# Gate, pool and control of a sparsified convolution block: the order of ScalarE's sums, of one spread on TensorE, and logits by transposes

## The chip, the cores and the metric

One core of a Trainium2 chip runs the kernel. The metric is the device time of one execution in microseconds, the median of the runs; less is better. The engines are called PE (TensorE), DVE (VectorE), ACT (ScalarE), POOL (GpSimd) and SP (SyncE, which only issues transfers here).

## The reference

For each of 32 samples x of 512 channels by 56 x 56 pixels (fp32), with two 512 x 512 weights:

```
x0 = x
x = group_norm(x, 32 groups)
x = relu(x)
x = where(max(x over pixels) - mean(x over pixels) < 0.5, 0, x)
bb = 1 - exp(-abs(max(x over channels) - mean(x over channels)))
x = bb * x
x_max = max(x over pixels)
pooled = mean(x over pixels)
control1 = sigmoid(pooled @ W1.T)
control3 = relu(pooled @ W3.T);  control3 = where(control3 < 1, 1.2, control3)
out = x0 + where(x < control1 * control3 * x_max, 0, x)
```

## The kernel before, in words

A sample is four tiles of 128 channels by 3136 pixels, of 1.6 MB each, in three rotating sets of buffers (`xs`). Tiles 0 and 1 are worked on in place; tiles 2 and 3 have their result in `rs`, in two sets. All engines run a program written out by hand, in the order of their code, and wait for each other by semaphores; there is no scheduler. The samples are pipelined: while sample s is gated, sample s+1 is loaded, measured and normalized, and the control of sample s-1 is finished.

PE does, for a sample s, in this order (the loop at L400): thirteen *turns* (`turn(s, i)`, L281), each of which transposes two blocks of 128 pixels of all four tiles into PSUM, eight transposes (the last one has four), so that DVE can reduce over the channels; between turns 1 and 3 the control of sample s-1 (`control_products` L365, `control_logits` L376), the means over channels (`mean_rows_of`, `turn_means`) and the pixel sums of sample s+1 (`sum_x`, L328); then four *spreads* (`spread(s, g)`, L310), which broadcast the gate bb of a group of pixels over 128 partitions into `ps_gate`; at the end some matmuls that nobody reads (`keep_clock`, L322) and the count of channels that fail the peak test (`count_fails`, L359). The turns use two PSUM buffers in turn, so turn i waits until DVE has reduced turn i-2 (`t_read`).

ACT's loop (L525) squares the tiles of sample s+1 with a sum (`square_tile`), copies PE's rows (`copy_control`, `copy_mean_rows`, `copy_means`), computes bb for the four groups of pixels (`gate_values(s, g)`, L490, three small instructions that wait for DVE's difference), normalizes the tiles of sample s+1 (`relu(s+1, t)`, L475; tiles 2 and 3 also wait for POOL's additions of an earlier sample), and sums the gated pixels (`pool_sum(s, j, t)`, L500: j = 0 is groups 0 and 1, 1536 columns; j = 1 and 2 are groups 2 and 3; each waits for DVE's gate of that tile). `pooled_ready` counts these sums.

DVE's loop (L712) reduces the turns (`block_max`, L653), takes the differences of maximum and mean (`differ`, L663), multiplies the tiles by the spread gate with a maximum (`gate(s, g, t)`, L669, waits for the spread of the group at t = 0), computes the peak test of the next sample (`peaks`, `margins`, `find_fails`), reads PE's count (`read_count`, L621) and branches on it (`settle_channels`; its end is `r_final`, on which PE's next turn 0 waits), and for sample s-1 the logits and the threshold (`control_sums` L682, `threshold`) and the last masking (`keep_tile`, L703). POOL adds the kept x back: it issues accumulating loads for tiles 0 and 1, and adds tiles 2 and 3 itself, after the small arithmetic of the group norm (`affine`). SP stores what is added and reloads the buffers, in a fixed order (L255 to L270); a reload waits for the store of its half tile.

The logits: PE's products leave six rows of partial sums for each of the two weights in `rows` (three parts by two accumulators). `control_logits` multiplies each of four column blocks of that copy by `row_part`, a matrix of zeros and ones with two columns, which sums the six rows of a weight into one column; DVE copies the resulting 128 x 8.

Of the kernel before, what the change touches and what calls it, by code (L numbers as in the profile page):

```python
# [8 lines left out]
ALU = mybir.AluOpType  # L9
ACT = mybir.ActivationFunctionType  # L10
AX = mybir.AxisListType

P = 128
# [32 lines left out]
def gated_sparsifier(nc, x, w1, w3, out):  # L46
    B, C, H, W = x.shape
# [23 lines left out]
    with ExitStack() as ctx:  # L71
        def sb(name, shape, dt=F32):
            return ctx.enter_context(nc.sbuf_tensor(name, shape, dt))
# [20 lines left out]
        sel = sb("sel", [P, T, 32])  # L94
        chan_avg = sb("chan_avg", [P, 63])
        row_pick = sb("row_pick", [P, NM])
        row_part = sb("row_part", [P, 2])
        ones = sb("ones", [P, 1])
        half_neg = sb("half_neg", [P, T])
        squares = sb("squares", [P, T + 2])  # L100
# [37 lines left out]
        ps_mean_rows = ps_gate[:, 0, 512:512 + MEAN_ROW]  # L138
        ps_count = small0[0:1, P:P + 1]
        ps_group = small1[:, 0:2 * T].rearrange("p (a t) -> p a t", t=T)  # L140
        ps_logits = small1[:, 8:8 + 2 * T]
        ps_control = ps_logits.rearrange("p (m o) -> p m o", o=T)
        ps_means = small0[:, P + 4:P + 4 + NM * MEAN_COLS].rearrange("p (i j) -> p i j", j=NM)
        mean_in_place = max_and_mean[:, :, :].rearrange("p (j i) c -> p i j c", i=MEAN_COLS)[:, :, :, 1]
        ps_rowsum = ps_gate[:, 1, 0:XCHUNK]
# [134 lines left out]
        def _(pe):  # L280
# [95 lines left out]
            def control_logits(s):  # L376
                pe.wait_ge(control_copied, s + 1)
                for o in range(T):
                    mm = pe.matmul(ps_control[:, :, o], control_sb[:, P * o:P * (o + 1)], row_part[:, :],  # L379
                                   start=True, stop=True)  # L380
                mm.then_inc(logits_mm, 1)

            pe.wait_ge(consts_ready, 1)
# [16 lines left out]
            for s in range(B):  # L400
                pe.wait_ge(r_final, s + 1)
                turn(s, 0)
                turn(s, 1)
                if s > 0:
                    control_products(s - 1, range(0, 2))
                turn(s, 2)
                if s > 0:
                    control_products(s - 1, range(2, T))
                    control_logits(s - 1)
                mean_rows_of(s)  # L410
                if s + 1 < B:
                    sum_x(s + 1, range(0, 2))
                turn_means(s)
                if s + 1 < B:
                    sum_x(s + 1, range(2, T))
                turn(s, 3)
                if s + 1 < B:
                    group_stats(s + 1)
                turn(s, 4)
                spread(s, 0)  # L420
                turn(s, 5)
                turn(s, 6)
                turn(s, 7)
                turn(s, 8)
                spread(s, 1)
                turn(s, 9)
                turn(s, 10)
                turn(s, 11)
                turn(s, 12)
                spread(s, 2)  # L430
                keep_clock(s, 2)
                spread(s, 3)
                if s + 1 < B:
                    keep_clock(s, 2)
                    count_fails(s + 1)
                    keep_clock(s, 1)
# [4 lines left out]
        def _(act):  # L441
# [83 lines left out]
            for s in range(B):  # L525
                has_next = s + 1 < B
                if has_next:
                    square_piece(s + 1, 0)
                if s > 0:
                    copy_control(s - 1)  # L530
                if has_next:
                    square_piece(s + 1, 1)
                if s > 0:
                    control_exp(s - 1)
                if has_next:
                    square_piece(s + 1, 2)
                    square_tile(s + 1, 1)
                    square_tile(s + 1, 2)
                copy_mean_rows(s)
                if has_next:  # L540
                    square_tile(s + 1, 3)
                copy_means(s)
                if has_next:
                    row_means(s + 1)
                gate_values(s, 0)
                if has_next:
                    copy_group(s + 1)
                    relu(s + 1, RELU_ORDER[0])
                gate_values(s, 1)
                if has_next:  # L550
                    relu(s + 1, RELU_ORDER[1])
                    relu(s + 1, RELU_ORDER[2])
                gate_values(s, 2)
                for t in range(3):
                    pool_sum(s, 0, t)
                gate_values(s, 3)
                if has_next:
                    relu(s + 1, RELU_ORDER[3])
                pool_sum(s, 0, 3)
                for j in range(1, NS):  # L560
                    for t in range(T):
                        pool_sum(s, j, t)
# [4 lines left out]
        def _(dve):  # L567
# [12 lines left out]
            dve.wait_ge(ident_ready, 1)  # L580
            dve.tensor_reduce(row_tile[:, :], ident[:, :].rearrange("p (k t g) -> p t k g", k=4, t=T), AX.XY,
                              ALU.add)
            dve.tensor_reduce(row_part[:, :], ident[:, :].rearrange("p (a m r) -> p m a r", a=2, m=2)[:, :, :, 0:NS],
                              AX.XY, ALU.add)
            dve.tensor_reduce(row_pick[:, :], ident[:, :].rearrange("p (k r) -> p r k", k=4)[:, 0:NM, :], AX.X,
                              ALU.add)
            dve.tensor_reduce(row_group[:, :], ident[:, :].rearrange("p (a g) -> p g a", g=8), AX.X, ALU.add)
# [93 lines left out]

            def control_sums(s):  # L682
                dve.wait_ge(logits_mm, s + 1)
                dve.tensor_copy(logits[:, :], ps_logits).then_inc(logits_ready, 1)
                dve.wait_ge(logits_ready, s + 1)
                dve.scalar_tensor_tensor(c3_high[:, :], logits[:, T:2 * T], CONTROL_FLOOR,
                                         logits[:, T:2 * T], ALU.is_ge, ALU.mult)
# [140 lines left out]
```

## Time and profile before

| | |
|---|---|
| runs, median of 3 (lowest to highest) | 1658.56 us (1657.56 to 1660.86) |
| the profiled execution, its own time | 1656.85 us |
| its span, first to last instruction | 1655.1 us |
| busy in the span: DVE / PE / ACT / POOL | 1464.5 / 1368.8 / 1346.1 / 604.5 us |
| mean granted clock of PE | 0.951 |
| DMA: moved, mean rate | 517.66 MB, 313 GB/s |

In the profile a row of the timeline gives the start, the duration, the engine and line, what it writes and reads, and in brackets how long the engine was idle just before and what released it. A step is the time from one sample to the next. A busy engine is not at its peak: PE's matmuls overlap, and their ends are modelled.

### The profile page before, as it was taken

The page shows a single profiled execution, that of the slowest core. Times are in us where ns is not written, and L with a number is a line of the kernel's source. Part 1 is how long each engine was busy: PE and PEld are TensorE (multiplying, and loading weights), DVE is VectorE, ACT ScalarE, POOL GpSimd, SP SyncE. Part 2 cuts the span into 40 slices and gives each one's busy share as a digit, 9 for nine tenths or more (in the row PEclk, how much of TensorE's full clock was granted, in tenths as well). Part 3 has the DMA queues.
Part 4 walks back from the last instruction along what each step waited for, and adds up shares of the span by engine and source line. Part 5 has one row for each costly group of instructions (what it writes and reads, how often), then busy time and mean ns, then how long its engine had stood idle before and what let it go on. Part 6 is the DMA issues. An engine that isn't in the chain of part 4 may idle for free.

```text
span 1655.1 us, 26670 instructions
## 1 busy us (share of the span) xinstructions
PE 1368.8 (83%) x10266; PEld 862.9 (52%) x10266; DVE 1464.5 (88%) x2192; ACT 1346.1 (81%) x2049; POOL 604.5 (37%) x414
## 2 busy tenths in 40 slices
PE   3798888888888889888889888889888888988861
PEld 1554555555555555455555455555555555545550
DVE  2599999989989999999999989999999999999997
ACT  6788988888988888888888888888898888888831
POOL 0032444432344442334442244443234444233440
PEclk8899999999999999999999999999999999999995
DMA  9349999999999999999999999999999999999973
GB/s 393 125 101 340 350 344 313 313 313 327 350 354 305 310 318 318 350 356 319 312 319 310 344 349 334 314 318 311 334 349 349 312 312 318 320 348 357 311 236 158
DMA packets 93345, 517.66 MB, mean 313 GB/s; under 512 B 10272, under 2 KB 10272, under 8 KB 93216
## 3 DMA queue, kind: packets, MB, share of 16 engines
q1 hardware_dynamic: 75360, 416.38, 62.5%
q0 software_dynamic: 17856, 99.56, 30.8%
q8 instruction: 81, 1.33, 0.3%
q14 instruction: 48, 0.39, 0.1%
HBM read 310.38 MB, written 205.52 MB: 312 GB/s over the span
## 4 chain that ended last, share of the span: by engine, by line
ACT 35%; DVE 30%; PE 29%; issue 4%; DMA 1%; DVEq 0%; SPq 0%; ACTq 0%
ACT junk L447 14%; DVE max_and_mean L657 13%; ACT rs L504 8%; PE ps_turn L288 8%; DVE xs L674 7%; PE ps_gate L337 6%; ACT rs L479 6%; DVE rs L674 6%; PE ps_gate L370 5%; ACT xs L504 4%; PE ps_gate L318 3%; PE ps_gate L379 2%; PE ps_gate L306 2%; ACT rows L508 1%; ACT rows L484 1%
## 5 line engine op out<-in xcount | busy, mean ns | idle before, releaser
L657 DVE TENSOR_REDUCE max_and_mean<-ps_turn 128x2 f32<-128x1024 f32 x384 | 462.4, 1218 | 34.3 <-PE ps_turn L288 32.7
L288 PE MATMUL ps_turn<-ident,xs 128*128 128x128 f32 (+1 forms) x1600 | 330.9, 290 | 147.6 <-DVE max_and_mean L657 125.6
L806 POOL TENSOR_TENSOR xs<-xs,rs 128x1568 f32<-128x1568 f32 x124 | 433.6, 3535 | 1.9 <-DVE rs L705 1.9
L797 POOL DMA_DIRECT2D xs<-in_x x124 | 111.6, 968 | 871.5 <-DVE xs L705 775.4
L447 ACT ACTIVATE junk<-xs 128x784 fp8e4<-128x784 f32 (+2 forms) x192 | 372.0, 1938 | 10.2 <-DMA xs<-in_x 2.5
L288 PEld LDWEIGHTS ps_turn<-ident,xs 128*128 128x128 f32 (+1 forms) x1600 | 191.6, 145 | 263.3 <-DVE max_and_mean L657 193.4
L288 PE MATMUL ps_turn<-ident,rs 128*128 128x128 f32 (+1 forms) x1600 | 318.3, 282 | 0.0
L674 DVE CUSTOM_DVE_ANT_0 xs<-xs,ps_gate 128x768 f32<-128x768 f32 (+1 forms) x256 | 243.7, 961 | 36.4 <-issue 36.4
L479 ACT ACTIVATE xs<-xs,shift,rstd 128x3136 f32<-128x3136 f32 x64 | 191.9, 2998 | 78.1 <-POOL shift L789 72.1
L318 PE MATMUL ps_gate<-ident,bb 128*128 128x128 f32 (+1 forms) x1600 | 229.8, 298 | 22.0 <-DVE ymax_parts L674 18.3
L318 PEld LDWEIGHTS ps_gate<-ident,bb 128*128 128x128 f32 (+1 forms) x1600 | 216.1, 211 | 51.5 <-DVE ymax_parts L674 42.2
L674 DVE CUSTOM_DVE_ANT_0 rs<-rs,ps_gate 128x768 f32<-128x768 f32 (+1 forms) x256 | 239.1, 961 | 0.0
L504 ACT ACTIVATE xs<-xs 128x1536 f32<-128x1536 f32 (+2 forms) x192 | 204.1, 1064 | 23.5 <-DVE ymax_parts L674 23.3
L705 DVE SCALAR_TENSOR_TENSOR rs<-rs,thres 128x3136 f32<-128x3136 f32 x64 | 222.5, 3477 | 0.2 <-issue 0.2
L705 DVE SCALAR_TENSOR_TENSOR xs<-xs,thres 128x3136 f32<-128x3136 f32 x64 | 220.3, 3482 | 1.1
L337 PE MATMUL ps_gate<-xs,sel 128*32 128x448 f32 x1792 | 206.0, 544 | 12.6 <-DMA xs<-in_x 12.6
L504 ACT ACTIVATE rs<-rs 128x1536 f32<-128x1536 f32 (+2 forms) x192 | 203.8, 1062 | 13.7 <-DVE ymax_parts L674 13.7
L288 PEld LDWEIGHTS ps_turn<-ident,rs 128*128 128x128 f32 (+1 forms) x1600 | 207.1, 145 | 1.5
L479 ACT ACTIVATE rs<-xs,shift,rstd 128x3136 f32<-128x3136 f32 x64 | 191.7, 2995 | 8.8 <-POOL xs L806 8.7
L325 PE MATMUL ps_turn<-wt,ident 128*128 128x512 f32 x314 | 161.2, 628 | 0.3
L337 PEld LDWEIGHTS ps_gate<-xs,sel 128*32 128x32 f32 x1792 | 62.6, 110 | 110.9 <-issue 110.3
L298 PE MATMUL ps_gate<-xs,chan_avg 128*32 128x512 f32 (+1 forms) x896 | 115.9, 542 | 0.0
(83 smaller groups left out, 1159.2 us busy)
## 6 DMA issues: line engine op xcount, KB each, us to landing
xs<-in_x SPq DMA_DIRECT2D x260, 784.0 KB, 14.0
out<-xs SPq DMA_DIRECT2D x256, 784.0 KB, 8.7
xs<-in_x POOLq DMA_DIRECT2D x124, 784.0 KB, 11.0
rs<-in_L_conv_W SPq DMA_DIRECT2D x2, 1024.0 KB, 17.7
```

Source lines behind the costliest of these rows:

```text
L288: mm = pe.transpose(ps_turn[0:w, n % 2, b - 2 * i, P * t:P * (t + 1)], r_tile(s, t)[:, P * b:P * b + w], ident[:, :])
L298: mm = pe.matmul(ps_mean_rows[32 * k:32 * k + 32, 0:w], chan_avg[:, 31 - j:63 - j], r_tile(s, t)[:, MEAN_ROW * j:MEAN_ROW * j + w], start= ...
L318: mm = pe.matmul(ps_gate[:, g % 2, first:first + w], bb[0:w, b:b + 1].to_broadcast([w, P]), ident[0:w, 0:w], start=True, stop=True)
L325: pe.matmul(ps_turn[:, NT * (s + 1) % 2, 0, :], ident[:, :], wt[:, 0, 0, :], start=True, stop=True, skip_group_check=True)
L337: mm = pe.matmul(ps_rowsum[32 * k:32 * k + 32, :], sel[:, t, :], x_tile(s, t)[:, XCHUNK * c:XCHUNK * (c + 1)], start=(q < 4), stop=(q >= N ...
L447: junk_step.step(act.activation(junk[:, cols], x_tile(s, t)[:, cols], ACT.Square, scale=float(HW) ** -0.5, accum_out=squares[:, part:part ...
L479: act.activation(r_tile(s, t), x_tile(s, t), ACT.Relu, bias=shift[:, t:t + 1], scale=rstd[:, t:t + 1], accum_out=rsum[:, t:t + 1]).then_in ...
L504: act.activation(y, y, ACT.Identity, accum_out=pooled[:, t, j:j + 1]).then_inc(pooled_ready, 1)
L657: ins = dve.tensor_reduce(max_and_mean[:, 2 * i:2 * i + 2, 0], ps_turn[:, n % 2, :, :], AX.X, ALU.max)
L674: dve.tensor_tensor_reduce(out=y, in0=y, in1=ps_gate[:, g % 2, 0:n], scale=1.0, scalar=0.0, op0=ALU.mult, op1=ALU.max, accum_out=ymax_part ...
L705: dve.scalar_tensor_tensor(r, r, thres[:, t:t + 1], r, ALU.is_ge, ALU.mult).then_inc(kept, 1)
L806: pool.tensor_tensor(o, o, half(r_tile(s - 1, t), h), ALU.add).then_inc(added, 1)
```

## The change

1. On ACT, in each sample, the sums of tiles 0 and 1 over groups 0 and 1 stand ahead of the last relu of the next sample as before, but the gate values of group 3 and the sum of tile 2 now stand behind it.
2. On PE the spread of group 0 stands behind turn 6 and no longer behind turn 4.
3. The logits are made by four transposes of the copied rows (128 x 128 each) into the upper half of `ps_gate`'s second part, and DVE sums the six columns of each weight out of PSUM (48 values to 8 per partition) where it copied 8. The constant `row_part` and the reduction that built it go.

```
-        row_part = sb("row_part", [P, 2])
...
-        ps_logits = small1[:, 8:8 + 2 * T]
-        ps_control = ps_logits.rearrange("p (m o) -> p m o", o=T)
+        ps_rows_turned = ps_gate[:, 1, 512:512 + C]
+        ps_logit_parts = ps_rows_turned.rearrange("p (o k m r) -> p m o k r", o=T, k=2, m=2)[:, :, :, :, 0:NS]
...
-                    mm = pe.matmul(ps_control[:, :, o], control_sb[:, P * o:P * (o + 1)], row_part[:, :],
-                                   start=True, stop=True)
+                    mm = pe.transpose(ps_rows_turned[:, P * o:P * (o + 1)], control_sb[:, P * o:P * (o + 1)],
+                                      ident[:, :])
...
                 turn(s, 4)
-                spread(s, 0)
                 turn(s, 5)
                 turn(s, 6)
+                spread(s, 0)
                 turn(s, 7)
...
                 gate_values(s, 2)
-                for t in range(3):
-                    pool_sum(s, 0, t)
-                gate_values(s, 3)
+                pool_sum(s, 0, 0)
+                pool_sum(s, 0, 1)
                 if has_next:
                     relu(s + 1, RELU_ORDER[3])
+                gate_values(s, 3)
+                pool_sum(s, 0, 2)
                 pool_sum(s, 0, 3)
...
-                dve.tensor_copy(logits[:, :], ps_logits).then_inc(logits_ready, 1)
+                dve.tensor_reduce(logits[:, :].rearrange("p (m o) -> p m o", m=2), ps_logit_parts, AX.XY, ALU.add
+                                  ).then_inc(logits_ready, 1)
```

PE, from the sums of group statistics on (L354 writes `ps_gate` from `squares`; L288 is a turn, L318 a spread; the second listing's line numbers are one less). Before, turn 4 and the spread of group 0:

```order
L354 MATMUL ps_gate<-squares,group_avg 128x1 x2
L288 MATMUL ps_turn<-ident,xs 128x128 x2
L288 MATMUL ps_turn<-ident,rs 128x128 x2
L288 MATMUL ps_turn<-ident,xs 128x128 x2
L288 MATMUL ps_turn<-ident,rs 128x128 x2
L318 MATMUL ps_gate<-ident,bb 128x128 x6
```

Of the change, the same place from turn 5 on (turn 4 stands just ahead):

```order
L287 MATMUL ps_turn<-ident,xs 128x128 x2
L287 MATMUL ps_turn<-ident,rs 128x128 x2
L287 MATMUL ps_turn<-ident,xs 128x128 x2
L287 MATMUL ps_turn<-ident,rs 128x128 x2
L287 MATMUL ps_turn<-ident,xs 128x128 x2
L287 MATMUL ps_turn<-ident,rs 128x128 x2
L287 MATMUL ps_turn<-ident,xs 128x128 x2
L287 MATMUL ps_turn<-ident,rs 128x128 x2
L317 MATMUL ps_gate<-ident,bb 128x128 x6
```

The six matmuls of the spread (two instructions each) have moved behind turns 5 and 6.

ACT, from the gate values of group 2 (128x6) to the first sums of group 2 (128x768). Before:

```order
L497 ACTIVATE bb<-absd,ones 128x6
L504 ACTIVATE xs,pooled<-xs 128x1536 x2
L504 ACTIVATE rs,pooled<-rs 128x1536
L493 ACTIVATE absd<-diff 128x7
L495 ACTIVATE absd<-absd 128x7
L497 ACTIVATE bb<-absd,ones 128x7
L479 ACTIVATE rs,rsum<-xs,shift,rstd 128x3136
L504 ACTIVATE rs,pooled<-rs 128x1536
L504 ACTIVATE xs,pooled<-xs 128x768 x2
```

Of the change:

```order
L496 ACTIVATE bb<-absd,ones 128x6
L503 ACTIVATE xs,pooled<-xs 128x1536 x2
L478 ACTIVATE rs,rsum<-xs,shift,rstd 128x3136
L492 ACTIVATE absd<-diff 128x7
L494 ACTIVATE absd<-absd 128x7
L496 ACTIVATE bb<-absd,ones 128x7
L503 ACTIVATE rs,pooled<-rs 128x1536 x2
L503 ACTIVATE xs,pooled<-xs 128x768 x2
```

The relu of tile 3 (128x3136) has moved ahead of the three small instructions of group 3 (128x7) and of the sum of tile 2.

## Rows read from the trace of the kernel before

**Rows 1.** DVE's copy of the logits: count, durations ns, first and last start us
```profile
L684 DVE COPY logits<-ps_gate x32: 165/166/167, 99.3 to 1621.5; 128x8 f32<-128x8 f32 x32
```

**Rows 2.** Stretches: us, busy PE, PEld, DVE, ACT, POOL; PEclk, DMA share, GB/s
```profile
798.28:847.42 49.14, 41.39 (x328) 25.62 (x324) 45.04 (x68) 41.99 (x65) 19.42 (x13) 1.00 0.99 328
...
864.70:868.10 3.40, 3.05 (x14) 2.53 (x15) 3.40 (x7) 2.64 (x8) 3.40 (x2) 0.50 1.04 434
```

**Rows 3.** Timeline of DVE, from block pair 3 to the logits and the next logits
```profile
803.27 2.35 DVE L657 TENSOR_REDUCE max_and_mean<-ps_turn 128x2 f32<-128x1024 f32 x2
806.32 1.22 DVE L657 TENSOR_REDUCE max_and_mean<-ps_turn 128x2 f32<-128x1024 f32 x1 [0.70 <-PE ps_turn L288]
...
826.10 0.35 DVE L608 TENSOR_REDUCE peak<-xs 128x2 f32<-128x192 f32 x1 [0.34 <-ACT rs L479]
...
827.96 0.14 DVE L623 CAST flag<-ps_gate 1x1 int32<-1x1 f32 x1
...
832.23 2.35 DVE L657 TENSOR_REDUCE max_and_mean<-ps_turn 128x2 f32<-128x1024 f32 x2
...
837.47 0.17 DVE L684 COPY logits<-ps_gate 128x8 f32<-128x8 f32 x1 [1.52 <-PE ps_gate L379]
...
886.61 0.17 DVE L684 COPY logits<-ps_gate 128x8 f32<-128x8 f32 x1 [1.52 <-PE ps_gate L379]
```

**Rows 4.** Timeline of PE in the same step
```profile
803.90 1.50 PE L318 MATMUL ps_gate<-ident,bb 128*128 128x128 f32 x12
805.24 0.38 PE L288 MATMUL ps_turn<-ident,xs 128*128 128x128 f32 x2
...
823.22 1.94 PE L318 MATMUL ps_gate<-ident,bb 128*128 128x128 f32 x14 [1.34 <-DVE ymax_parts L674]
825.09 1.98 PE L325 MATMUL ps_turn<-wt,ident 128*128 128x512 f32 x4
827.16 0.34 PE L362 MATMUL ps_gate<-ones,fails 128*1 128x1 f32 x8
...
833.60 0.44 PE L288 MATMUL ps_turn<-ident,xs 128*128 128x128 f32 x2
...
836.38 1.05 PE L379 MATMUL ps_gate<-row_part,rows 128*128 128x2 f32 x8 [0.72 <-ACT rows L508]
```

**Rows 5.** Timeline of ACT in the same step, first sums to last relu
```profile
816.74 1.48 ACT L504 ACTIVATE xs<-xs 128x1536 f32<-128x1536 f32 x1 [0.26 <-DVE ymax_parts L674]
...
818.74 1.49 ACT L504 ACTIVATE xs<-xs 128x1536 f32<-128x1536 f32 x1 [0.43 <-DVE ymax_parts L674]
...
820.75 1.48 ACT L504 ACTIVATE rs<-rs 128x1536 f32<-128x1536 f32 x1 [0.43 <-DVE ymax_parts L674]
...
822.29 0.21 ACT L493 ACTIVATE absd<-diff 128x7 f32<-128x7 f32 x1
...
822.98 2.99 ACT L479 ACTIVATE rs<-xs,shift,rstd 128x3136 f32<-128x3136 f32 x1
```

**Rows 6.** Timeline of POOL: its four additions in this step
```profile
805.58 14.00 POOL L806 TENSOR_TENSOR xs<-xs,rs 128x1568 f32<-128x1568 f32 x4
```

**Rows 7.** Groups by shape, the logits' products: busy us, mean ns, idle before
```profile
L379 PE MATMUL ps_gate<-row_part,rows 128*128 128x2 f32 x256 | 33.7, 254 | 22.9 <-ACT rows L508 22.9
```

**Rows 8.** Waits, whole run: us in total, times, longest
```profile
PE ps_gate L337 <- DMA xs<-in_x: 12.6, 4, 7.8
```

**Rows 9.** A step's last load: SP's issue, us to landing, and ACT's square of it
```profile
442.96 0.33 SPq L222 DMA_DIRECT2D xs<-in_x  x1
...
838.33 0.33 SPq L222 DMA_DIRECT2D xs<-in_x  x1
...
xs<-in_x SPq DMA_DIRECT2D x1, 784.0 KB, 7.5
...
451.77 2.81 ACT L447 ACTIVATE junk<-xs 128x3136 fp8e4<-128x3136 f32 x1
...
845.90 2.82 ACT L447 ACTIVATE junk<-xs 128x3136 fp8e4<-128x3136 f32 x1
```

More of the change, by code:

```diff
@@ L582, in _ @@
                               ALU.add)
-            dve.tensor_reduce(row_part[:, :], ident[:, :].rearrange("p (a m r) -> p m a r", a=2, m=2)[:, :, :, 0:NS],
-                              AX.XY, ALU.add)
             dve.tensor_reduce(row_pick[:, :], ident[:, :].rearrange("p (k r) -> p r k", k=4)[:, 0:NM, :], AX.X,
```

## The prediction

> **What bounds the kernel now.** I began with the rhythm. The sums of the logits run once per sample, and their first and last start [rows 1] put 31 steps into 1522.2 us, 49.1 us each; in the middle of the run it is 49.14 (837.47 to 886.61, [rows 3]). So 31 of these steps are the time, and what the edits are worth is read from one of them. The busy table of one such stretch [rows 2] has VectorE (DVE) at 45.04 of 49.14 us and the DMA engines at a share of 0.99; ScalarE (ACT) has 42, TensorE (PE) 41. No engine is full, so the step is a loop of waits, and the DMA engines are right behind it.
>
> Next the engines' own order in time. DVE's idle places [rows 3] are where such a loop can be cut: 0.70 before the transposed block of 806.32 is reduced, 0.34 before the peaks, and 1.52 before the logits are copied. PE's rows [rows 4] say what made the first: the spread of group 0, twelve matmuls from 803.90, stands between two transposes, and the next one begins at 805.24. ACT's rows [rows 5] say what leads to the third: it waits 0.26, 0.43 and 0.43 for DVE's gates of group 1 before its first three sums, does gate values (822.29) and the last relu (822.98 plus 2.99), and then nine more sums without a pause. Their end releases PE's products of the control, those the copy, and that the logits. From the logits the loop goes on over ACT's squares and over DVE's keep instructions, and PE's sums, to the next spread.
>
> **The change part by part**, in the times of the step that ends at 837.47.
>
> 1. *The spread behind two more transposes.* Turn 5 now follows turn 4. It must wait for the reduction of block pair 3, the first half of the two at 803.27 (2.35 for both), read by 804.5. A turn takes 1.08 from its first matmul to DVE's start (805.24 to 806.32), 1.14 after a wait, so DVE can go on at 805.68 in place of 806.32: **0.64** earlier. Turn 6 waits for pair 4 (805.62), keeps PE until 806.6, and the spread of 1.34 plus its drain ends at 808.1. DVE wants it after pair 5, the difference and pair 6, from 805.68 also about 808.1. I cost the later spread at nothing, since DVE's own two reductions cover it, but with a margin of under 0.1: whatever the spread is late, the first gate waits. Bounds: from nothing to 0.3 given back.
>
> 2. *Two sums ahead of the last relu.* With DVE 0.64 earlier ACT doesn't wait for its first sum (ready 816.06, ACT free at 816.38); the second waits 0.25 (818.09 plus the hand-over, ACT free at 817.84), and the third is moved behind the relu. The relu of tile 3 must also wait for POOL's fourth addition, 805.58 plus 14.00 [rows 6], 819.58 and the hand-over; ACT is there at 819.6. So it starts at 819.65, ends at 822.64, gate values take 0.69 as now, the third sum 1.46, and the fourth starts at 824.79 where it now starts at 825.97: **1.18** earlier, and so are the eight behind it. This gain of ACT is not yet one of the step.
>
> 3. *Gate values 3 behind the relu.* They begin at 822.64 and not at 822.29, so PE's spread of group 3, 823.22 now, begins at 823.57. Behind it stand two fills and then the count of the failed channels. Its four instructions (825.09 now, 825.44 then) follow at 0.43, so the count can start at 827.26; now it starts at 827.16, when DVE's margins are ready, and it takes 0.34. DVE, free of the 0.34 and 0.64 ahead, reaches the flag at 826.98 instead of 827.96 and now **waits 0.6** for the count; it is read at 827.64, 0.32 earlier than now. Behind that wait on DVE stand three gates and the first reduction of the next sample, 832.23 now, 831.91 then. PE's turn 2 needs that reduction's end: 833.17, now 833.60. So of the 1.18 of ACT and the 0.98 of DVE only **0.43** reaches PE; the copy and the logits follow at their old distance (836.38 less 0.43). Reading the flag takes no longer than now.
>
> 4. *Logits by transposes.* Today four products of two columns are eight matmul instructions (256 for 32 samples, [rows 7]), from 836.38 to DVE's copy at 837.47, 1.09. A transpose of 128 columns is one instruction, and two of a turn last 0.38 (805.24): 0.27 each, 0.11 apart. The first after a wait lasts 0.06 longer (0.44 for two at 833.60). Four take three gaps, 0.27, 0.06 and the hand-over of 0.04: 0.70. That gives **0.39**. DVE's copy of 8 columns takes 0.17; the reduction of 48 to 8 out of PSUM is not in the trace. Bounds: 0.17, the copy, and 0.35, the reduction of 192 at 826.10; by size it is nearest the copy, and I take 0.20, **0.04** lost. A bank of PSUM that no other step uses then holds the transposes, so nothing is queued on it. The constant that is no longer built lies in the start, under PE's wait of up to 7.8 us for the first load [rows 8]: nothing.
>
> Sum on the loop of engines: 0.43 + 0.39 - 0.04 = **0.78** per step. Everything downstream, DVE's keep and ACT's squares, hangs on the logits and moves with them, so the step would be 48.36.
>
> 5. *The loads.* Each step's last load is queued behind the stores and can't be issued sooner than its buffer is stored, so it moves with the DMA engines, not with ACT. It lands 7.5 after its issue [rows 9]. In the tightest step that I found, issued at 838.33, it landed at 845.83 and ACT squares that tile from 845.90: 0.07 to spare. In one of the loosest, issued at 442.96, it landed at 450.46 for 451.77: 1.31. Nearly all others lie between. The chain that sets it starts at the first keep instruction, which releases the accumulating loads, then the stores, then the reloads, and with the engines at 0.99 it has little to give. When the step gets shorter by the spare, ACT waits for the load, and DVE behind it for the means (its difference of group 0 stands just behind ACT's copy of them). Spares from 0.07 to 1.31 make a floor of 47.8 to 49.07, its middle at 48.45. Engines want 48.36, loads 48.45 with such a scatter: I take 48.5, a gain of **0.64** per step.
>
> Here a rule speaks against the change. The rows show a last load landing 7.5 after its issue both in the tight and in the loose step. The Trainium skill (DMA: Bandwidth & Descriptors, Queues, rings and completion order) says that a DMA engine takes turns between the queues for which it has work. If so, accumulating loads that come 0.8 earlier take turns with the tail of the reloads on engines that are behind, and delay it by about as much as the step would gain; the floor would then be 49.07, the tight end above, and the sum nearly nothing. I treat it as a rival.
>
> **From a step to the time.** 30 full steps at 0.64 are 19.2. The last sample has no successor; its spread and logits give 0.9. The profiled execution took 1656.85, its span 1655.1; 1656.85 - 20.1 = 1636.8. The median of the runs, 1658.56, stands 1.7 above it, so I forecast **1638.5**.
>
> **Rivals.**
> - *The loads don't bind* (the floor falls as triggers come earlier). For: the DMA engines' share counts transfers that run slowly, too, and most steps have spare. Then 0.78 per step: 30 x 0.78 + 0.9 = 24.3, **1634**. Chance 0.25.
> - *The loads bind fully*, by turn-taking or because the slow engines are full: 0.1 to 0.3 per step, 1655 to **1649**. For: a share of 0.99. Against: PE's waits for loads are 12.6 us in the whole list, four times, at the start [rows 8], and none stands in the middle of the run. Chance 0.15, half of it within 0.2% of now.
> - *The later spread gives it back*: its margin is under 0.1. With 0.3 lost at the first gate, and ACT's second sum and the relu 0.3 later with it, the flag comes 0.3 later, and 0.48 is left: **1643**. Chance 0.13.
> - *Slower: the clock.* PE's clock falls to half, 1.2 GHz, in stretches such as 864.70 to 868.10 [rows 2], after turns with idle gaps of up to 1.86 between them. It costs nothing there, since DVE is busy for all 3.40 of it. If the changed pattern of gaps moved such a stretch by 7 us onto spread 3, the fills and the count, that work of 3.4 at full clock would take up to 1.7 more. The flag, turn 2 and the logits would be late by it; it decides from 0.78. Then 0.92 lost per step, **1686**. Against: the gaps ahead of those turns hardly change. Chance 0.05.
>
> **How the numbers follow.** The forecast itself has 0.42 (1635 to 1643). The range, 1630 to 1651, takes in the two faster cases with the bounds of the reduction, the later spread, and the better half of the binding loads; it leaves out about 0.13. A measurement of this kernel can tell about 0.2%, 3.3 us: faster 0.88, the same 0.07 (fully bound loads), slower 0.05.
>
> **What would show it.** Right: DVE's wait of 0.70 before block pair 5 under 0.15; the 0.34 before the peaks gone, and a wait of about 0.6 before the flag in its place; four transposes from ACT's copy to DVE's reduction in 0.7, the reduction 0.2; a step of 48.4 to 48.6 with some waits of ACT for loads. Wrong: a wait before the first gate of group 0, a step that follows the loads at 49, or a half clock in the stretch of spread 3 and the count.

## The result, and the profile after

| | before | after |
|---|---|---|
| median of the runs (lowest to highest) | 1658.55 us (1657.56 to 1660.86) | 1651.25 us (1646.05 to 1652.45) |
| the profiled execution, its span | 1656.85, 1655.1 us | 1646.05, 1644.2 us |
| mean granted clock of PE | 0.951 | 0.949 |
| busy DVE / PE / ACT | 1464.5 / 1368.8 / 1346.1 us | 1465.9 / 1347.1 / 1340.7 us |

Six runs of each give a ratio of 0.9953, with a 95% interval from 0.9942 to 0.9965: 7.3 us less, where 20.1 were forecast. The time lies 0.25 us above the upper end of the range. The profiled execution is the fastest of the six; it gained 10.8.

First DVE in the timeline of the kernel after, a step like that of [rows 3]: start, duration, engine and line, what it writes and reads, and in brackets the idle time ahead and its releaser.

```profile
779.24 0.21 DVE L682 TENSOR_REDUCE logits<-ps_gate 128x8 f32<-128x48 f32 x1 [1.12 <-PE ps_gate L378]
...
794.32 3.63 DVE L655 TENSOR_REDUCE max_and_mean<-ps_turn 128x2 f32<-128x1024 f32 x3
...
816.10 0.34 DVE L606 TENSOR_REDUCE peak<-xs 128x2 f32<-128x192 f32 x1
...
818.70 0.15 DVE L621 CAST flag<-ps_gate 1x1 int32<-1x1 f32 x1 [0.67 <-PE ps_gate L361]
...
827.72 0.21 DVE L682 TENSOR_REDUCE logits<-ps_gate 128x8 f32<-128x48 f32 x1 [1.12 <-PE ps_gate L378]
```

Block pairs 3, 4 and 5 now run as three without a pause, so the wait of 0.70 is gone, and so is the 0.34 ahead of the peaks. A wait of 0.67 for the flag has come in their place. The logits wait 1.12, where it was 1.52, and the step is 827.72 - 779.24 = 48.48, where it was 49.14.

PE in the same step, to set against [rows 4]:

```profile
797.65 1.50 PE L317 MATMUL ps_gate<-ident,bb 128*128 128x128 f32 x12
...
814.54 1.94 PE L317 MATMUL ps_gate<-ident,bb 128*128 128x128 f32 x14 [2.24 <-DVE ymax_parts L672]
816.41 1.99 PE L324 MATMUL ps_turn<-wt,ident 128*128 128x512 f32 x4
818.32 0.34 PE L361 MATMUL ps_gate<-ones,fails 128*1 128x1 f32 x8
...
827.03 0.66 PE L378 MATMUL ps_gate<-ident,rows 128*128 128x128 f32 x4 [0.72 <-ACT rows L507]
```

The spread of group 0 stands behind turn 6. PE's pause ahead of the spread of group 3 has grown from 1.34 to 2.24; behind that spread come the two fills and the count (L361), and it is this count that DVE's flag now waits for. The transposes start 0.69 ahead of DVE's reduction.

So far this is the forecast. What the forecast lacks is in the other steps. The distances between the 32 starts of the logits are the steps:

| | before | after |
|---|---|---|
| first logits | 99.27 | 97.79 |
| commonest step | 49.13 to 49.14 | 48.46 to 48.48 |
| mean of the first 30 steps | 49.223 | 48.797 |
| steps over 50 among them | 50.06 | 50.10, 50.35, 50.13 |
| last step, with no next sample | 45.49 | 48.87 |

From before to after, the start gives 1.5, 30 steps give 30 x 0.426 = 12.8, and the last step costs 3.4; 33.6 from the last logits to the end is the same in both. That is the 10.8 of the profiled execution. A gain of 0.67, that of the commonest step, in all 30 would have been 20.1; the other 7.3 went into longer steps, which now add 9.8 to a common step in each place, and 2.6 before. Of the 9.8, the half clock in the three steps over 50 makes 4.9, and waits of DVE for the means in four steps make 2.5; both are shown below. The rest stands in the same samples as the 2.6 of before.

One of the three steps over 50: PE and DVE in the timeline of the kernel after, and the stretch 377.10 to 380.50 (us, busy PE, PEld, DVE, ACT, POOL; PEclk, DMA share, GB/s).

```profile
375.90 2.39 PE L317 MATMUL ps_gate<-ident,bb 128*128 128x128 f32 x14 [2.37 <-ACT bb L496]
378.22 3.12 PE L324 MATMUL ps_turn<-wt,ident 128*128 128x512 f32 x4
381.27 0.34 PE L361 MATMUL ps_gate<-ones,fails 128*1 128x1 f32 x8
...
381.65 0.15 DVE L621 CAST flag<-ps_gate 1x1 int32<-1x1 f32 x1 [2.29 <-PE ps_gate L361]
...
377.10:380.50 3.40, 3.40 (x9) 1.95 (x8) 2.19 (x8) 3.40 (x9) 0.00 (x0) 0.50 0.98 410
```

The granted clock is 0.50, that is 1.2 GHz, in the end of the spread and in the fills. From the spread's start to the fills' end it takes 5.44, where it took 3.86 at 2.4 GHz. DVE's wait for the flag grows from 0.67 to 2.29, by 1.62, and the step grows from 48.48 to 50.10, by as much. In 24 of the 30 steps of after the half clock falls only within 27 to 35 us behind the logits, as in 24 of the 30 before, and costs the step nothing there (but for one step of before, in which it lasts to 35.5 and DVE waits 0.35 for the flag). In these three it starts 36.6 to 36.8 us behind the logits, on the spread and the fills.

The last load of a step, late: ACT and DVE in another step, with SP's issue of that load, which landed 7.5 later, at 1179.02.

```profile
1171.52 0.33 SPq L221 DMA_DIRECT2D xs<-in_x  x1
...
xs<-in_x SPq DMA_DIRECT2D x1, 784.0 KB, 7.5
...
1179.09 2.82 ACT L446 ACTIVATE junk<-xs 128x3136 fp8e4<-128x3136 f32 x1 [0.37 <-DMA xs<-in_x]
...
1182.22 0.17 DVE L665 TENSOR_REDUCE diff<-max_and_mean 128x6 f32<-128x12 f32 x1 [1.00 <-ACT max_and_mean L487]
```

ACT waits for the load, squares it in 2.82, and only then copies the means that DVE's difference needs. The waits of the whole run (us in total, times, longest):

```profile
DVE flag L621 <- PE ps_gate L361: 28.0, 32, 2.4
DVE diff L665 <- ACT max_and_mean L487: 11.4, 7, 8.5
ACT junk L446 <- DMA xs<-in_x: 4.7, 9, 0.9
```

One wait for the means, of 8.2 to 8.8, stands at the start of every kernel here, before too, and so do three of ACT's waits for loads, 2.5 in all. The other six waits for the means make 2.9; before has one of 0.3 there, and no late load.

### The profile page after: what moved, and what is told of

The parts are those of the page before. It is cut to its first block, busy times and chain, and to the rows that moved or that the text cites. A ratio compares the mean times of both kernels' runs of the same rounds, so it can differ in the third digit from the quotient of the medians.

```text
span 1644.2 us, 26413 instructions
## 1 busy us (share of the span) xinstructions
PE 1347.1 (82%) x10138; PEld 844.4 (51%) x10138; DVE 1465.9 (89%) x2191; ACT 1340.7 (82%) x2049; POOL 605.1 (37%) x414
## 4 chain that ended last, share of the span: by engine, by line
DVE 53%; PE 18%; ACT 13%; DMA 7%; issue 3%; POOL 2%; SPq 2%; DVEq 1%; ACTq 0%
DVE max_and_mean L655 15%; DVE rs L704 10%; DVE xs L672 8%; DVE xs L704 8%; DVE rs L672 7%; ACT junk L446 6%; PE ps_turn L287 5%; DMA out<-xs 4%; PE ps_turn L324 4%; PE ps_gate L317 4%; ACT rs L478 3%; DMA xs<-in_x 3%; PE ps_gate L369 2%; POOL xs L805 2%; ACT xs L503 2%
## 5 line engine op out<-in xcount | busy, mean ns | idle before, releaser
L672 DVE CUSTOM_DVE_ANT_0 xs<-xs,ps_gate 128x768 f32<-128x768 f32 (+1 forms) x256 | 244.0, 962 | 37.1 <-issue 36.6
L324 PE MATMUL ps_turn<-wt,ident 128*128 128x512 f32 x314 | 165.0, 641 | 0.2
```

The costliest lines, as they stand in the source:

```text
L324: pe.matmul(ps_turn[:, NT * (s + 1) % 2, 0, :], ident[:, :], wt[:, 0, 0, :], start=True, stop=True, skip_group_check=True)
L672: dve.tensor_tensor_reduce(out=y, in0=y, in1=ps_gate[:, g % 2, 0:n], scale=1.0, scalar=0.0, op0=ALU.mult, op1=ALU.max, accum_out=ymax_part ...
```

## Experiments

Each was timed in turns with the kernel before; "step" is its commonest step. My theory was that late loads keep some 5 us of the gain and half clocks on the fills the rest; the rivals were that either keeps all of it, or that the engines' loop is longer in most executions than in the profiled one. That the order of ACT's sums costs came in as a rival later, with the parts.

### Lighter stores, before and after

The stores of the second halves of tiles 2 and 3 move 392 of 1568 columns; the output's other columns there are left out.

```
+                kept_cols = 392 if h == 1 and t in KEPT_X else HALF
-                sp.dma_start(dram_half(out_tiles, s, t, h), half(x_tile(s, t), h)
+                sp.dma_start(dram_half(out_tiles, s, t, h)[:, 0:kept_cols], half(x_tile(s, t), h)[:, 0:kept_cols]
```

> The changed kernel, but of the second halves of tiles 2 and 3 only 392 of 1568 columns are stored, 1.2 MB of 16 MB per step less (the rest of these halves is left out of the output). Theory A: in the changed kernel the engines' loop takes 48.46 us per step, 0.67 less than before, which is 21 us in all; about 7 were measured, because loads that land late give back some 5 us and half-clock stretches of PE ahead of the spread of group 3 the rest. Then lighter transfers take the late loads away: 5 to 8 us below the change's 1651.25, near 1645, and no step is long without a half clock in it. Rival B, loads don't matter and PE's clock gives back all: within 2 us of 1651. Rival C, the loop itself is longer in most runs than in the profiled one: within 2 us of 1651 too, with steps of 48.6 and more.

> The kernel before with the same lighter stores (the same columns left out). Theory A: before, the tightest load had 0.07 us to spare and DVE didn't wait for it, so lighter transfers are worth little: within 2 us of 1658.5. Rival B: the same. Rival D, the kernel before was already bound by its transfers: 5 us or more below 1658.5.

After: 1641.97 us (1641.19 to 1643.57), ratio 0.9903 [0.9889, 0.9917], 9.3 below the change as it is, somewhat more than expected. Before: 1657.25, 0.9990 [0.9981, 0.9998], 1.5 below, as expected; the profiled execution of the lighter after saves 1.3 behind its last logits, and so does that of the lighter before, so that 1.5 may well be the end alone. The waits of the lighter kernel after:

```profile
DVE diff L666 <- ACT max_and_mean L488: 8.8, 2, 8.5
ACT junk L447 <- DMA xs<-in_x: 2.5, 3, 0.9
DVE flag L622 <- PE ps_gate L362: 28.6, 32, 2.3
```

The three waits of ACT that are left stand at the start: the steps have no late load any more. But the commonest step is 48.46 to 48.47, as in after, and three steps of 50.05 to 50.08 with the half clock on the fills are still there. So transfers don't set the common step. They do cost some 7.8 of the median (9.3 less 1.5), in steps that stand out.

### More fills ahead of the spread of group 3

To keep PE busy in its pause of 2.24:

```
                 spread(s, 2)
-                keep_clock(s, 2)
+                keep_clock(s, 4)
                 spread(s, 3)
```

> The changed kernel with four fill matmuls in place of two ahead of the spread of group 3, where PE now idles 2.24 us (1.34 before the change). Theory A: in the profiled execution three steps of about 50.1 us have the half clock 35 us behind the logits, on that spread, the fills and the count; with the gap filled the clock stays and these 5 us go: 1646 to 1648. Rival B: 1640 or less, since the clock would be all that was given back. Rival E, the fills themselves delay the spread or the clock falls elsewhere: 1650 or more.

> Both: four fills and lighter stores (the same columns left out). Theory A: nothing is left to give back, 31 steps of 48.46 us: 1635 to 1640. Rivals C and E: 1645 or more.

1652.03 us (1647.97 to 1660.32), 0.9960 [0.9946, 0.9974], no gain; with lighter stores 1646.58, 0.9936 [0.9924, 0.9949], 4.6 worse than lighter stores alone. The half clock 36 us behind the logits is gone, as it should be. But in its profiled execution, one of the slower ones, DVE waits 12 times for the means behind the start, 9.2 us in all. Steps of 49.4 to 49.9 stand there without the half clock on the fills, and two of 51.1 and 53.5 with one 17 us behind the logits. With lighter stores, steps of 48.9 to 49.2 are those in which the half clock at 29 us makes the longer fills late. Fills are not free here, since the spread and the count queue behind them. Both times came out as the rival of costly fills had them, and my expectation missed; the theory that the half clock alone holds the gain fell too.

### Each part alone, and two of three

Part 2 alone, and part 3 alone:

```
                 turn(s, 4)
-                spread(s, 0)
                 turn(s, 5)
                 turn(s, 6)
+                spread(s, 0)
```

> The kernel before with the spread of group 0 behind turn 6 alone. Known by now: clean steps of 49.13 before, 48.78 with the logits alone, 48.15 with both, so the spread should be worth 0.63: Theory A: clean steps of 48.5, 19 us in all less some 3 for late loads: 1640 to 1646. Rival F, it gains less alone since the late logits then hide it: steps of 48.7 and more, 1647 or more.

A first run of part 2 gave no result. For it, by the sum of the prediction, steps of 48.6 and 1645 to 1650 had been expected; the expectation above already knew the two parts below.

```
-                    mm = pe.matmul(ps_control[:, :, o], control_sb[:, P * o:P * (o + 1)], row_part[:, :],
-                                   start=True, stop=True)
+                    mm = pe.transpose(ps_rows_turned[:, P * o:P * (o + 1)], control_sb[:, P * o:P * (o + 1)],
+                                      ident[:, :])
...
-                dve.tensor_copy(logits[:, :], ps_logits).then_inc(logits_ready, 1)
+                dve.tensor_reduce(logits[:, :].rearrange("p (m o) -> p m o", m=2), ps_logit_parts, AX.XY, ALU.add
+                                  ).then_inc(logits_ready, 1)
```

> The kernel before with the logits by transposes alone. Theory A: 0.39 less for the transposes, 0.04 more for the reduction: clean steps of 48.79, 11 us in all, loads hardly late: 1647 to 1650. Rival: the reduction out of PSUM or a wait on DVE takes it back, 1656 or more.

Part 1 alone:

```
                 gate_values(s, 2)
-                for t in range(3):
-                    pool_sum(s, 0, t)
-                gate_values(s, 3)
+                pool_sum(s, 0, 0)
+                pool_sum(s, 0, 1)
                 if has_next:
                     relu(s + 1, RELU_ORDER[3])
+                gate_values(s, 3)
+                pool_sum(s, 0, 2)
```

> The kernel before with ACT's new order alone (relu of tile 3 ahead of the gate values of group 3 and the third sum). Theory A: ACT wins 0.43, but the spread of group 3 and the count come later and DVE waits for the flag: 0.1 per step or nothing, 1655 to 1659. Rival G, the order is worth its 0.43 per step: 1646 or less. Rival H, the longer gap ahead of the spread of group 3 lets PE's clock fall there in some steps: 1660 or more.

Parts 2 and 3, which is the change with that diff turned back:

```
                 gate_values(s, 2)
-                pool_sum(s, 0, 0)
-                pool_sum(s, 0, 1)
+                for t in range(3):
+                    pool_sum(s, 0, t)
+                gate_values(s, 3)
                 if has_next:
                     relu(s + 1, RELU_ORDER[3])
-                gate_values(s, 3)
-                pool_sum(s, 0, 2)
                 pool_sum(s, 0, 3)
```

> The change without ACT's new order. Theory A: the same loop as the whole change within 0.1 us per step, the same late loads, but PE's gap ahead of the spread of group 3 stays near 1.3 us, so no half clock falls on it: 1 to 5 us below the change, 1646 to 1650. Rival G: ACT's order is needed for the gain, 1654 or more.

| kernel | step | against before | median us (lowest to highest) | ratio |
|---|---|---|---|---|
| part 2, the spread | 48.50 | -0.64 | 1643.51 (1641.86 to 1645.58) | 0.9909 [0.9894, 0.9925] |
| part 3, the logits | 48.78 | -0.36 | 1648.09 (1646.84 to 1650.02) | 0.9941 [0.9928, 0.9954] |
| part 1, ACT's order | 49.36 | +0.22 | 1667.14 (1666.40 to 1671.19) | 1.0062 [1.0049, 1.0075] |
| parts 2 and 3 | 48.15 | -0.99 | 1644.49 (1635.96 to 1650.18) | 0.9914 [0.9893, 0.9936] |
| all | 48.46 | -0.67 | 1651.25 (1646.05 to 1652.45) | 0.9953 [0.9942, 0.9965] |

The parts of the common step add up: 0.64 and 0.36 are 1.00, measured 0.99. ACT's order takes 0.22 from before, and 0.31 from the other two parts. By its time this kernel of part 1 met the rival, but not by the mechanism: 28 of its first 30 steps lie at 49.35 to 49.70, and none of the 30 has a half clock on the fills. PE and DVE in its timeline:

```profile
728.88 1.94 PE L318 MATMUL ps_gate<-ident,bb 128*128 128x128 f32 x14 [1.24 <-DVE ymax_parts L675]
730.74 1.99 PE L325 MATMUL ps_turn<-wt,ident 128*128 128x512 f32 x4
732.66 0.34 PE L362 MATMUL ps_gate<-ones,fails 128*1 128x1 f32 x8
...
733.03 0.15 DVE L624 CAST flag<-ps_gate 1x1 int32<-1x1 f32 x1 [0.67 <-PE ps_gate L362]
...
742.46 0.17 DVE L685 COPY logits<-ps_gate 128x8 f32<-128x8 f32 x1 [1.51 <-PE ps_gate L379]
...
791.82 0.17 DVE L685 COPY logits<-ps_gate 128x8 f32<-128x8 f32 x1 [1.51 <-PE ps_gate L379]
```

DVE waits 0.67 for the count, and PE's granted clock is 1.00 from 728.90 to 733.00. The moved gate values make spread, fills and count later, and that wait decides the step; the sums that ACT does sooner don't.

Parts 2 and 3 alone came out within what was expected of them. The two together did not: their step is 0.31 shorter than that of the whole change, where 0.1 at most had been expected, and 1644.49 lies below the 1646 to 1650. The expectation had put no price on ACT's order. Still, 2 with 3 was no faster than 2 alone, though its step is 0.35 shorter; the next experiments say why.

### What the shortened step runs into

Parts 2 and 3 with the lighter stores of above; then, leaving nothing out, with ACT's copy of the means moved ahead of its square of the tile that is loaded last; then the same move on the whole change.

```
                 copy_mean_rows(s)
+                copy_means(s)
                 if has_next:
                     square_tile(s + 1, 3)
-                copy_means(s)
```

> Spread and logits with the lighter stores (second halves of tiles 2 and 3 stored in 392 of 1568 columns, the rest left out). Theory A: no late loads: steps of 48.15, 1628 to 1633. If late loads are not what makes its steps long: 1640 or more.

> Spread and logits as changed, ACT's sums in the old order, and ACT squares tile 3 behind the copy of the means and no longer ahead of it. Nothing is left out. Theory A: the late load then finds ACT 1.3 us later, where ACT now waits for PE's pixel sums, and DVE's difference no longer stands behind it: clean steps stay 48.15 and most late loads cost nothing: 1632 to 1639. Rival I, the transfers themselves are too slow for 48.15, so the lateness only grows: 1641 or more. Rival J, the square pushes the row means back: clean steps of 48.4 and more.

> The change with that square behind the copy of the means. Nothing is left out. Theory A: the 9 us that lighter stores won come back in full: 1640 to 1644, with clean steps of 48.46 and the half clocks ahead of the count still there. Rival I: 1648 or more.

Lighter stores: 1624.92 us (1624.66 to 1626.77), 0.9798 [0.9784, 0.9811], step 48.15, none over 48.5. The moved copy: 1627.74 (1625.79 to 1633.05), 0.9820 [0.9806, 0.9833], step 48.05. Both beat their expectations. The waits of the whole run, of parts 2 and 3 first:

```profile
DVE diff L664 <- ACT max_and_mean L487: 20.0, 18, 8.5
ACT junk L446 <- DMA xs<-in_x: 12.5, 25, 1.7
```

and with the moved copy:

```profile
DVE diff L664 <- ACT max_and_mean L487: 8.5, 1, 8.5
ACT junk L446 <- DMA xs<-in_x: 8.2, 17, 0.9
DVE flag L620 <- PE ps_gate L361: 0.9, 2, 0.5
```

At a step of 48.15 loads are late 25 times, 22 of them behind the start, and DVE waits 17 times for the means behind the start, 11.5 us in all; steps of 49.84, 51.47 and 49.92 with a half clock about 17 us behind the logits come on top. With the copy moved loads are still late 17 times, 14 of them behind the start, but DVE no longer waits for the means there: the wait ran through the place of the copy in ACT's code.

On the whole change the same move was a miss: 1653.56 us (1646.57 to 1658.69), 0.9971 [0.9957, 0.9984], no gain that can be told. That is the time of the rival that the transfers are too slow, but not its mechanism: loads are late only three times behind the start.

```profile
DVE diff L665 <- ACT max_and_mean L487: 8.5, 1, 8.5
DVE flag L621 <- PE ps_gate L361: 37.3, 32, 2.5
```

The waits for the means went there too, but seven steps of 50.05 to 50.40 have the half clock on the fills, and the wait for the flag grew from 28.0 to 37.3.

### The count ahead of a fill

If the wait for the flag is what ACT's order costs, a count with one fill less ahead of it should give it back:

```
-                    keep_clock(s, 2)
-                    count_fails(s + 1)
                     keep_clock(s, 1)
+                    count_fails(s + 1)
+                    keep_clock(s, 2)
```

On part 1 alone, on the whole change with the moved copy, and on parts 2 and 3 with the moved copy:

> ACT's new order alone (clean steps of 49.36, 1667.1) with one fill moved behind the count. Theory A: the wait for the flag goes, and the order is then worth what the sums gain: steps of 48.9 to 49.1, 1653 to 1659. Rival K: 1664 or more.

> The change with the square of tile 3 behind the copy of the means, and one of the two fills ahead of the count moved behind it. Nothing is left out. Theory A (ACT's order loses because the flag stands behind the gate values of group 3, the spread and two fills): the count comes 0.86 earlier, DVE's wait of 0.67 for it goes, steps of 47.8 to 48.0, and a half clock on the spread costs less since the flag then has slack: 1620 to 1632. Rival K, ACT's order costs its 0.31 elsewhere: clean steps stay at 48.4 and the time at 1645 or more.

> Spread, logits and the later square with ACT's sums in the old order (1627.7), and one fill moved behind the count. Nothing is left out. Theory A: DVE doesn't wait for the flag in that order, so nothing changes: 1626 to 1631, clean steps of 48.05. Rival K: if the count's place matters by itself, 1622 or less.

| kernel, with the count moved | step, without and with | median us (lowest to highest) | ratio |
|---|---|---|---|
| part 1 | 49.36, 48.60 | 1647.88 (1643.39 to 1651.53) | 0.9931 [0.9917, 0.9945] |
| all, copy moved | 48.47, 47.62 | 1632.09 (1627.88 to 1637.97) | 0.9842 [0.9824, 0.9859] |
| parts 2 and 3, copy moved | 48.05, 48.05 | 1626.33 (1626.19 to 1628.64) | 0.9812 [0.9799, 0.9825] |

PE and DVE of part 1 with the moved count:

```profile
624.45 1.94 PE L318 MATMUL ps_gate<-ident,bb 128*128 128x128 f32 x14 [1.24 <-DVE ymax_parts L675]
626.31 1.12 PE L325 MATMUL ps_turn<-wt,ident 128*128 128x512 f32 x2
627.37 0.34 PE L362 MATMUL ps_gate<-ones,fails 128*1 128x1 f32 x8
...
627.85 0.14 DVE L624 CAST flag<-ps_gate 1x1 int32<-1x1 f32 x1
...
637.27 0.17 DVE L685 COPY logits<-ps_gate 128x8 f32<-128x8 f32 x1 [1.52 <-PE ps_gate L379]
```

The wait for the flag is gone and the step is 0.76 shorter: the cost of ACT's order was the count behind the fills, and without it that order gains, 48.60 against 49.14. This did better than expected. On the whole change it gives the shortest step of all, 47.62, shorter than expected, and a time at the upper end of what was expected. Its profiled execution has six steps of 50.2 to 51.8 with a half clock some 11 us behind the logits, and the loads are late 22 times (16.1 us, of which the start has 2.5):

```profile
DVE max_and_mean L655 <- PE ps_turn L287: 26.5, 25, 3.7
ACT junk L446 <- DMA xs<-in_x: 16.1, 22, 1.3
DVE flag L621 <- PE ps_gate L361: 4.3, 17, 1.1
```

On parts 2 and 3 the flag hardly waited, and nothing changes, as expected. 1626.33 us is the fastest that leaves nothing out, with the moved copy alone within its interval; ACT's order is in neither.

## Why the prediction came out as it did

The sign was right and the common step nearly so; the size was not, and the time fell outside the range. What failed is the way from a step to the time: I took one clean step 30 times, with the loads as a small charge in each and the clock at nothing. The miss of 12.75 us adds up so: 30 steps gave 12.8 in place of 19.2, the last sample lost 3.4 in place of gaining 0.9, and the median stands 5.2 above the profiled execution in place of 1.7; the start, not forecast, gave 1.5 (the first logits stand at 97.5 to 100.7 in the traces of all kernels here). Step by step:

1. *The spread.* Forecast 0.64 earlier, with the margin under 0.1 as the doubt. Alone it gave 0.64 per step, and the first gate of group 0 doesn't wait in after. Right, and the rival of the later spread is out.
2. *Two sums ahead of the relu, gate values behind it (steps 2 and 3).* The mechanism was right: the count is late, DVE waits 0.67 (forecast 0.6), and the 1.18 of ACT gives the step nothing. Letting 0.43 of the spread's 0.64 through meant a cost of 0.21; it is 0.31. Behind the logits the spread of group 3 begins 0.41 later (forecast 0.35) and its count 3.78 behind it (forecast 3.69), so the flag is read 0.17 earlier and not 0.32. I folded the order into one minimum and never priced the part by itself: in the common step it costs 30 x 0.31 = 9.3 us, and in the medians, 1651.25 against 1644.49 without it, 6.8.
3. *The logits.* Forecast 0.39 less 0.04; alone 0.36, the transposes 0.69 (0.70), the reduction 0.21 (0.20). Right. With step 2 the loop of engines comes to 0.67, not 0.78: 3.3 us over 30 steps. That the common step is 48.46 to 48.48, and 48.5 was forecast, is luck: the loop was taken 0.11 too short, and a charge of 0.14 for the loads made up for it.
4. *The loads.* This term of the sum failed in kind. I charged a floor, 0.14 in each step, 4.2 us in all. No step has such a floor: with lighter stores the common step stays the same. Late loads strike some steps, and where ACT's copy of the means stands behind the square of the late tile, DVE pays for them. Lighter stores take 7.8 off the median beyond what they take off before. I wrote that a rule spoke against the change, with a floor of 49.07. By the Trainium skill (DMA: Bandwidth & Descriptors, Queues, rings and completion order), a DMA engine takes turns between queues that have work. The common step of after is 48.46 and of parts 2 and 3 48.15, so the price that I drew from it is refuted; what the rule says of the turns themselves no run here shows.
5. *The clock.* The sum has nothing for it. As a rival I gave it 0.05, as a loss of 1.7 in all steps or none. It came in 3 of 30, at 1.62 each, about 4.9 us, and in seven with the moved copy. It is one of the signs of being wrong that I had named. "The gaps ahead of those turns hardly change" was wrong where it mattered: PE's pause ahead of the spread of group 3 went from 1.34 to 2.24.
6. *The last sample.* Forecast 0.9 gained; the last step lost 3.4. I counted the spread and the logits there and not ACT's order. Of the loss 1.6 is the clock on turns: the half clock now falls on turns 5 and 6 and the spread behind them, and DVE waits 0.93, 0.28 and 0.42 for them. Another 1.58 is in the wait for the logits, 6.42 where it was 4.84, and most of it is ACT's order. With no relu of a next sample to do, ACT stands idle ahead of the gate values of group 3 until DVE has their difference, and the sum of tile 2 waits behind them: the sums take 16.10 from the first start to the last end, where they took 14.64. PE's products then take 4.51 for 4.00, with the half clock on them, and the transposes give 0.39 back. DVE, the stretch of the half clock (columns as above) and ACT of after:

```profile
1579.85 1.23 DVE L655 TENSOR_REDUCE max_and_mean<-ps_turn 128x2 f32<-128x1024 f32 x1 [0.93 <-PE ps_turn L287]
1581.56 1.22 DVE L655 TENSOR_REDUCE max_and_mean<-ps_turn 128x2 f32<-128x1024 f32 x1 [0.28 <-PE ps_turn L287]
1583.20 0.95 DVE L672 CUSTOM_DVE_ANT_0 xs<-xs,ps_gate 128x768 f32<-128x768 f32 x1 [0.42 <-PE ps_gate L317]
...
1610.58 0.21 DVE L682 TENSOR_REDUCE logits<-ps_gate 128x8 f32<-128x48 f32 x1 [6.42 <-PE ps_gate L378]
...
1575.20:1582.00 6.80, 4.15 (x20) 4.16 (x21) 5.55 (x6) 0.62 (x3) 5.26 (x2) 0.50 1.04 213
...
1596.72 0.21 ACT L492 ACTIVATE absd<-diff 128x7 f32<-128x7 f32 x1 [1.97 <-DVE diff L665]
...
1597.41 1.47 ACT L503 ACTIVATE rs<-rs 128x1536 f32<-128x1536 f32 x1
```

and ACT and DVE of before:

```profile
1607.64 1.48 ACT L504 ACTIVATE rs<-rs 128x1536 f32<-128x1536 f32 x1 [0.43 <-DVE ymax_parts L674]
...
1609.19 0.21 ACT L493 ACTIVATE absd<-diff 128x7 f32<-128x7 f32 x1
...
1621.46 0.17 DVE L684 COPY logits<-ps_gate 128x8 f32<-128x8 f32 x1 [4.84 <-PE ps_gate L379]
```

The eight traces with ACT's new order have last steps of 47.96 to 49.53, the eight without it of 45.23 to 47.95. The half clock on the turns is not the change's alone: before with lighter stores has that wait of 0.93 too, and a last step of 47.25.
7. *From the profiled execution to the median.* I added the 1.7 by which the median of before stood above its profiled execution; after it is 5.2. The runs of the kernel spread more now. With lighter stores they lie together (1641.19 to 1643.57), though the profiled one of them still has three steps with the half clock on the fills; so late loads, with what they bring on, seem to make most of the 5.2.

Open: how the 5.2 divides between late loads and more half clocks, since each disturbance can bring on the other. Also open is what puts the half clock on the fills. PE's pause ahead of the spread of group 3 is argued to invite it, not shown to. In after and with the moved copy all ten such steps have the whole pause of 2.24 or more, and before it is never over 1.34. But three more steps of after, and six with the moved copy, have the whole pause and no half clock there. With the moved copy 13 of 30 steps have the whole pause, in after 6, which goes with the seven half clocks and the three; a half clock just ahead makes the fills before the pause longer, and so the pause shorter, so the two can't be told apart here. The whole change with the count moved and the copy not was not run.

## What to carry to other kernels

Where a change has several parts, price each part alone: two parts here gave 1.00 per step and the third took 0.31 back, and the sum of the three hid a loss that one run would have shown. A count, flag or other small result should not be queued behind matmuls that nobody reads, nor a copy that the critical engine wants behind a load that may be late: moving one such copy was worth 16.8 us on parts 2 and 3, and moving the count 19.3 on part 1. Each is worth something only where that wait decides: the copy gained nothing on the whole change, nor the count on parts 2 and 3. The DMA engines, nearly full, were no floor in each step here; they made some steps long. So look at the whole list of steps and at the spread of the runs, not at one typical step.

## What the runs showed of the hardware

- In 24 of 30 steps of before, and of after, the half clock fell only 27 to 35 us behind the logits, and cost nothing there but for one wait of 0.35. In three steps of after it fell some 7 to 10 us later and cost 1.62 a step, at nearly the same mean clock of the whole run (0.951 and 0.949): the mean clock tells nothing of its price.
- Four fp32 transposes of 128 x 128 took 0.66 on PE; eight matmul instructions, for four fp32 products of two columns, took 1.05 [rows 4]. On DVE the sum of 48 values of PSUM to 8 took 0.21, the copy of 8 0.17.
- A DMA share of 0.99 in a stretch [rows 2] left room for a step 1.5 us shorter: the commonest step went down to 47.62 with nothing left out.
